# Key projections ahead of the Wv·Wo product, four key tiles by column halves, and key weights through two DMA queues

### What does this kernel compute?

```python
# x: 8 x 2048 x 512, all weights 512 x 512, fp32
q = softmax(x @ Wq, axis=-1)                  # over the features
k = softmax(x @ Wk, axis=-2)                  # over the tokens
ctx = (k.T @ (x @ Wv)) / sqrt(32)
x1 = layernorm(x + (q @ ctx / 512) @ Wo + bo)
w = int4_rounded(kernel)
out = layernorm(x1 + x1 @ w + bias + (x1 @ a) @ b)
```

### What was edited?

The walk starts with the key stage. The first four x tiles and Wk come first; Wk arrives as eight pieces (four chunks by two column halves), the left halves through ScalarE's DMA queue and the rest through SyncE's. `K_spread` computes the left half of the key columns for tiles 0 to 3, then the right half, in four PSUM banks. `VO(m)` follows key tile 4 + m, now with split pieces for m = 0 too. Splits, quantising and evictions move to other tiles of the walk.

```diff
-XT_LOADS = ((0, 1), (1, 2), (2, 4), (4, 8), (8, 12), (12, 16))
+FOLD_AT, FOLDED = 4, CH - FOLDS_FROM          # FOLDS_FROM = 0
+SPREAD = 4
+WQ_AT = {5: (0,), 6: (1,), 7: (2, 3)}
+QUANTISE_AT = (7, 11, 12, 13)
+VO_SPLIT_AT = (8, 9, 10, 14)
+A_SPLIT_AT, B_SCALED_AT, B_SPLIT_AT = 8, 13, 14
+XT_LOADS = ((0, 1), (1, 2), (2, 4), (4, 6), (6, 8), (8, 12), (12, 16))
 # walk
-    for m in range(CH):
-        step("VO", m)
-    for c in range(CH):
-        step("WK", c)
-    step("X", 0)
-    step("X", 1)
-    step("X", 2)
+    step("warm")
+    step("X", 0)
+    for c in range(CH):
+        step("WK", 0, c)
+    for t in range(1, SPREAD):
+        step("X", t)
+    for c in range(CH):
+        step("WK", 1, c)
+    step("K_spread")
     for t in range(TILES):
-        if t + 3 < TILES:
-            step("X", t + 3)
+        folds = FOLD_AT <= t < FOLD_AT + FOLDED
+        if t == 0:
+            step("X", SPREAD)
+        if t == FOLD_AT + FOLDED:
+            step("X", t + 1)
+        if t >= FOLD_AT + FOLDED and t + 2 < TILES:
+            step("X", t + 2)
+        if folds:
+            step("VO_pieces", FOLDS_FROM + t - FOLD_AT)
         step("K", t)
+        if folds:
+            step("X", t + 1)
+            step("VO", FOLDS_FROM + t - FOLD_AT)
...
 # SyncE
-                for m in range(CH):
-                    vo(m)
-                sp.dma_start(wk32, Wk.rearrange("(c p) n -> p c n", p=P)).then_inc(wk_loaded, 16)
                 xt(0)
                 xt(1)
                 xt(2)
+                for c in range(CH):
+                    sp.dma_start(wk32[:, c, HALVES[1]], Wk[chunk(c), HALVES[1]]).then_inc(wk_loaded[1][c], 16)
                 xt(3)
+                vo(0)
+                vo(1)
+                xt(4)
+                vo(2)
+                vo(3)
 # ScalarE
+            def setup():
+                for c in range(CH):
+                    nc.scalar.dma_start(wk32[:, c, HALVES[0]], Wk[chunk(c), HALVES[0]]).then_inc(wk_loaded[0][c], 16)
+            def WK(h, c):
+                act.wait_ge(wk_loaded[h][c], 16)
+                nc.scalar.activation(wk[:, HI, c, HALVES[h]], wk32[:, c, HALVES[h]], copy).then_inc(S["wk_high"], 1)
 # TensorE
             def VO(m):
                 if m == 0:
-                    warm()
-                    pe.wait_ge(vo_loaded[m], 16)
-                    for c in range(CH):
-                        mm(SUMS[c][:, :], vo32[:, m, WV, chunk(c)], vo32[:, m, WO, :], start=True, stop=False)
-                    return
+                    pe.wait_ge(S["k_stored"], SPREAD - 1)
+                pe.wait_ge(S["vop_low"], 2 * m + 2)
...
+            def K_spread():
+                for h, half in enumerate(HALVES):
+                    for t in range(SPREAD):
...
+                        if h == 0:
+                            pe.wait_ge(S["xt_high"], t + 1)
+                        last = product(KEYS[t][:, half], from_xp(t), lambda piece, c: wk[:, piece, c, half],
+                                       high_there, low_there, x_low_there)
+                        if h == 1:
+                            last.then_inc(S["k_psum"], 1)
```

More of the change, by code:

```diff
@@ L58 @@
 LATE_TURNED_AT = {7: 11, 8: 12, 9: 13, 10: 14, 11: 15}
-XT_LOADS = ((0, 1), (1, 2), (2, 4), (4, 8), (8, 12), (12, 16))
+FOLDS_FROM = 0
+FOLD_AT, FOLDED = 4, CH - FOLDS_FROM
[5 more added lines that the diff above has]
+XT_LOADS = ((0, 1), (1, 2), (2, 4), (4, 6), (6, 8), (8, 12), (12, 16))
 def load_of(t):
@@ L75, in walk @@
     step("setup")
-    for m in range(CH):
-        step("VO", m)
+    step("warm")
+    step("X", 0)
     for c in range(CH):
-        step("WK", c)
-    step("X", 0)
-    step("X", 1)
-    step("X", 2)
-    for t in range(TILES):
-        if t + 3 < TILES:
-            step("X", t + 3)
-        step("K", t)
[L90 to L96, removed]
-            step("a_split")
-        if t == 3 * CH:
+        step("WK", 0, c)
[4 more added lines that the diff above has]
+    step("K_spread")
+    for t in range(TILES):
+        folds = FOLD_AT <= t < FOLD_AT + FOLDED
[7 more added lines that the diff above has]
+            step("VO_pieces", FOLDS_FROM + t - FOLD_AT)
+        step("K", t)
+        if folds:
+            step("X", t + 1)
+            step("VO", FOLDS_FROM + t - FOLD_AT)
+        for c in WQ_AT.get(t, ()):
+            step("WQ", c)
+        if t in QUANTISE_AT:
+            step("quantise", QUANTISE_AT.index(t))
+        if t == A_SPLIT_AT:
+            step("a_split")
+        if t in VO_SPLIT_AT:
+            step("VO_split", VO_SPLIT_AT.index(t))
+        if t == B_SCALED_AT:
+            step("b_scaled")
+        if t == B_SPLIT_AT:
             step("b_split")
@@ L339, in build @@
         ATTN, FEED, LOW_RANK = TURN + SUMS[0:2], SUMS[3:4] + PROJ, SUMS[2]
+        KEYS = SUMS[0:3] + [PROJ[1]] + [PROJ[t % 2] for t in range(SPREAD, TILES)]
         LAST = FEED[(TILES - 1) % 3], ATTN[(TILES - 1) % 4]
@@ L351, in build @@
         vo_loaded = [sem(f"vo_loaded{m}") for m in range(CH)]
-        wk_loaded, wq_loaded, ffn_loaded, ab_loaded, bo_loaded = (
-            sem(f"{n}_loaded") for n in ("wk", "wq", "ffn", "ab", "bo"))
+        wk_loaded = [[sem(f"wk_loaded{h}_{c}") for c in range(CH)] for h in range(2)]
+        wq_loaded, ffn_loaded, ab_loaded, bo_loaded = (
+            sem(f"{n}_loaded") for n in ("wq", "ffn", "ab", "bo"))
         xt_loaded = [sem(f"xt_loaded{k}") for k in range(len(XT_LOADS))]
@@ L390, in setup @@
                 xt(2)
+                for c in range(CH):
+                    sp.dma_start(wk32[:, c, HALVES[1]], Wk[chunk(c), HALVES[1]]).then_inc(wk_loaded[1][c], 16)
                 xt(3)
+                vo(0)
[3 more added lines that the diff above has]
+                vo(3)
                 sp.dma_start(wq32, Wq.rearrange("(c p) n -> p c n", p=P)).then_inc(wq_loaded, 16)
-                xt(4)
                 sp.dma_start(a32, a6).then_inc(ab_loaded, 16)
@@ L397, in setup @@
                 xt(5)
+                xt(6)
                 sp.dma_start(bo_all[:, :], bo.rearrange("(a n) -> a n", a=1).broadcast_to([P, D])
@@ L512, in _, with VO_pieces @@
             copy, identity, exp = ACT.Copy, ACT.Identity, ACT.Exp
-            def VO(m):
-                if m == 0:
-                    return
+            def setup():
+                for c in range(CH):
+                    nc.scalar.dma_start(wk32[:, c, HALVES[0]], Wk[chunk(c), HALVES[0]]).then_inc(wk_loaded[0][c], 16)
+            def VO_pieces(m):
                 act.wait_ge(vo_loaded[m], 16)
@@ L519, in VO @@
                     nc.scalar.activation(vop[:, m, w, HI, :], vo32[:, m, w, :], copy).then_inc(S["vop_high"], 1)
-            def WK(c):
-                act.wait_ge(wk_loaded, 16)
-                nc.scalar.activation(wk[:, HI, c, :], wk32[:, c, :], copy).then_inc(S["wk_high"], 1)
+            def WK(h, c):
+                act.wait_ge(wk_loaded[h][c], 16)
+                nc.scalar.activation(wk[:, HI, c, HALVES[h]], wk32[:, c, HALVES[h]], copy).then_inc(S["wk_high"], 1)
             def X(t):
                 act.wait_ge(xt_loaded[load_of(t)], 16)
-                if t == TILES - 2 * CH:
-                    act.wait_ge(S["vo_psum"], CH - 1)
+                if t >= TILES - 2 * CH:
+                    act.wait_ge(S["vo_psum"], (t - (TILES - 2 * CH)) // 2 + 1)
                 nc.scalar.activation(xp[:, t, HI, :], rows[:, t, :], copy).then_inc(S["xt_high"], 1)
@@ L533, in K @@
                 act.wait_ge(S["k_psum"], t + 1)
-                if t >= TILES - CH:
+                if t < CH:
+                    act.wait_ge(S["wk_low"], CH + t + 1)
+                elif t < TILES - CH:
+                    act.wait_ge(S["vop_low"], 2 * ((t - CH) // 2 + 1))
+                else:
                     act.wait_ge(S["wq_high"], CH)
                     act.wait_ge(S["wq_low"], CH)
-                nc.scalar.activation(keys[:, t, :], PROJ[t % 2][:, :], copy).then_inc(S["k_stored"], 1)
+                nc.scalar.activation(keys[:, t, :], KEYS[t][:, :], copy).then_inc(S["k_stored"], 1)
             def VO_split(c):
-                act.wait_ge(S["vo_psum"], CH - 1)
+                act.wait_ge(S["vo_psum"], CH)
                 nc.scalar.activation(wvo[:, HI, c, :], SUMS[c][:, :], copy).then_inc(S["vo_high"], 1)
@@ L634, in N2 @@
                                      scale=stats2[:, t, 2:3]).then_inc(S["out_ready"], 1)
-            walk({"VO": VO, "WK": WK, "X": X, "K": K, "VO_split": VO_split, "a_split": a_split, "b_split": b_split,
+            walk({"setup": setup, "VO_pieces": VO_pieces, "WK": WK, "X": X, "K": K, "VO_split": VO_split, "a_split": a_split, "b_split": b_split,
                   "Uhigh": Uhigh, "WQ": WQ, "ffn_split": ffn_split, "Qx": Qx, "TP": TP, "W": W, "W1": W1, "KB": KB,
@@ L654, in setup, with VO_pieces, WK @@
                 V.memset(one_rows[LOW_ROWS, :], 0.0).then_inc(S["ones_set"], 1)
-            def VO(m):
-                if m == 0:
-                    return
+            def VO_pieces(m):
```

(55 more changed lines are left out.)

### Where does the old version spend its time?

The page is one execution under the profiler, slowest core; times in us unless marked ns, Lnnn a source line. Parts: engine busy times, 40 slices in busy tenths (PEclk is TensorE's granted clock), DMA queues, the critical chain, the costliest instruction groups (busy, mean ns, idle before and its releaser), DMA issues.

```text
span 254.3 us, 3417 instructions; the slowest of 8 cores (252.1 to 254.3 us)
## 1 busy us (share of the span) xinstructions
PE 244.7 (96%) x1097; PEld 199.7 (79%) x1097; DVE 178.6 (70%) x336; ACT 121.7 (48%) x217; POOL 83.4 (33%) x146
## 2 busy tenths in 40 slices
PE   4999999999999999999999999999999999999991
PEld 2488888888888888888888888888888888887780
DVE  0555678695567597777766557767978787889784
ACT  2563666422574557766544222435333454446641
POOL 1000034000062243343220001135556668667942
PEclk9999999999999999999999999999999999999998
DMA  6999999321004214222210203557455565454533
GB/s 158 287 322 324 310 320 316 89 64 65 0 0 132 74 43 132 74 86 83 82 40 6 84 0 99 162 159 240 128 153 153 142 187 170 151 165 136 195 124 124
DMA packets 32368, 35.47 MB, mean 139 GB/s; under 512 B 3328, under 2 KB 19840, under 8 KB 32352
## 3 DMA queue, kind: packets, MB, share of 16 engines
q1 hardware_dynamic: 27744, 26.88, 37.1%
q10 hardware_dynamic: 4608, 8.39, 8.7%
HBM read 22.68 MB, written 12.58 MB: 139 GB/s over the span
## 4 chain that ended last, share of the span: by engine, by line
PE 73%; DVE 9%; DMA 5%; POOL 3%; issue 3%; ACT 3%; SPq 1%; ACTq 0%; POOLq 0%; DVEq 0%
PE bank L879 15%; PE bank L881 15%; PE bank L880 15%; PE bank L943 6%; PE bank L945 6%; PE bank L944 6%; PE bank L1015 3%; DVE moments L812 2%; PE bank L899 2%; DMA keys<-in_WvTo 2%; DVE rows L831 2%; DVE x_turned L743 2%; POOL xp L481 2%; DMA turned<-x_turned 1%; ACT rows L626 1%
## 5 line engine op out<-in xcount | busy, mean ns | idle before, releaser
L471 POOL TENSOR_TENSOR keys<-keys,kmax 128x512 f32<-128x512 f32 x16 | 20.7, 1296 | 57.4 <-DVE xnp L646 24.2
L1015 PE MATMUL bank<-wk,xp 128*128 128x512 f32 (+1 forms) x136 | 32.0, 377 | 0.0
L1015 PEld LDWEIGHTS bank<-wk,xp 128*128 128x128 f32 x136 | 24.4, 188 | 4.5
L626 ACT ACTIVATE rows<-rows,stats 128x512 f32<-128x512 f32 x16 | 13.1, 816 | 29.9 <-POOL stats L493 29.2
L879 PE MATMUL bank<-wq,xp 128*128 128x512 f32 x64 | 25.1, 392 | 0.0
L879 PE MATMUL bank<-attn,xp 128*128 128x512 f32 x64 | 24.9, 390 | 0.0
L881 PE MATMUL bank<-wq,xp 128*128 128x512 f32 x64 | 24.9, 390 | 0.0
L880 PE MATMUL bank<-attn,xp 128*128 128x512 f32 x64 | 24.9, 390 | 0.0
L881 PE MATMUL bank<-attn,xp 128*128 128x512 f32 x64 | 24.9, 389 | 0.0
L880 PE MATMUL bank<-wq,xp 128*128 128x512 f32 x64 | 24.9, 389 | 0.0
L879 PE MATMUL bank<-wk,xp 128*128 128x512 f32 x64 | 24.9, 389 | 0.0
(11 more groups left out here) (125 smaller groups left out, 556.6 us busy)
## 6 DMA issues: line engine op xcount, KB each, us to landing
rows<-in_x SPq DMA_DIRECT2D x16, 256.0 KB, 8.9
turned<-ffn ACTq DMA_DIRECT2D x16, 256.0 KB, 2.0
ffn<-turned SPq DMA_DIRECT2D x64, 64.0 KB, 2.4
turned<-x_turned ACTq DMA_DIRECT2D x16, 256.0 KB, 2.9
keys<-turned SPq DMA_DIRECT2D x64, 64.0 KB, 2.6
out_dram<-rows SPq DMA_DIRECT2D x16, 256.0 KB, 2.6
rows<-in_xT SPq DMA_DIRECT2D x3, 1024.0 KB, 17.7
keys<-in_WvTo SPq DMA_DIRECT2D x4, 512.0 KB, 7.3
```

The costliest lines, as they stand in the source:

```text
L471: tt(keys[:, j, :], keys[:, j, :], kshift[:, :], ALU.subtract).then_inc(S["k_shifted"], 1)
L626: nc.scalar.activation(rows[:, t, :], rows[:, t, :], identity, bias=stats1[:, t, 3:4], scale=stats1[:, t, 2:3]).then_inc(S["x1_ready"], 1)
L1015: mm(bank[:, part], xp[:, t, piece, chunk(c)], ffn[:, HI, c, part], start=c == 0 and piece == HI, stop=False)
```

### How fast was the old version?

| what | value |
|---|---|
| times of three runs | 256.59, 276.66, 276.88 us |
| profiled execution, its own time | 256.8 us |
| its span on the slowest core | 254.3 us (cores: 252.1 to 254.3) |
| mean granted TensorE clock | 0.995 to 0.999 on all cores |
| TensorE busy | 244.7 us (96%) |
| VectorE, ScalarE, GpSimd busy | 178.6, 121.7, 83.4 us |
| DMA moved | 35.47 MB, mean 139 GB/s |

### What did the forecast say?

TensorE was taken to bound the kernel: start, spread, lower clock, gaps, Wv·Wo and twelve tiles sum to 63.1 us for the projection stage, against 62.6 before; with half of a possible 1 to 3 us off, 255.8 us, range 252.8 to 258.8.

### Faster or slower?

Change in run time: +2.1%.

| | before | after |
|---|---|---|
| times of six runs each, lowest to highest | 256.52 to 277.10 us | 261.03 to 295.03 us |
| median | 276.77 us | 261.88 us |
| ratio after to before | | 1.0209, interval 1.0137 to 1.0282 |
| profiled execution; its span | 256.8; 254.3 us | 261.03; 258.9 us |
| first query product, mean of the eight cores | 62.7 us | 67.2 us |

The ratio leaves out executions in which the cores of a die ran at a lower clock throughout (four of the six of before, near 277 us, and the one of 295.03 us), which is why it goes against the medians. The change makes the kernel some 2% slower.

A forecast was written before the change was run, and what follows sets the result against it.

The forecast's parts named there:

- the copies and their low pieces, chunk by chunk, cost about 1 us of gaps: Start of the projection stage: copying and splitting the weight chunks was to leave TensorE about 1 us of gaps.
- TensorE starts near 5.3 us: Kernel start: 384 KB estimated landed about 1 us sooner than 512 KB, then two copies; first product near 5.3 us.
- The lower clock is only moved: some 2 us lost, as before: TensorE's lower clock level at the start moves onto the key spread: about four us of it, some 2 us lost.
- The sum: End of the projection stage: 5.3 + 11.5 + 2 + 1 + 10.8 + 32.5 = 63.1 us; before, near 62.6 us.
- the full-width products: Projection stage behind the spread: Wv·Wo with 48 products, 10.8 us, and twelve key tiles, 32.5 us.
- a hoped-for 1 to 3 us: Projection stage: 1 to 3 us less if the clock rises sooner or there are no gaps; half of it weighed.
- The half-width products: Key spread: 96 products of 256 columns at 0.12 to 0.14 us each, 11.5 us at least against 10.8 full-width.
- The first step of Wv·Wo by pieces instead of fp32: Projection stage: m = 0, 4.91 us in plain fp32 before, joins the 48 piece products of Wv·Wo, 10.8 us together.
- the way named for a slower kernel: Key spread: gaps hold TensorE's lower clock, 96 products at 0.21 us, about 7 us more, 262 us; chance 0.07.

### Why was the prediction wrong?

The forecast was 255.8 us, within 252.8 to 258.8; the kernel took 261.88 us, 2.1% more than before.

**Where the loss lies.** The main cause is that TensorE was put to work on data that had not landed. Before, the first 512 KB gave it 4.91 us of fp32 products, the lower clock of the start included. After, each 128 KB piece of the left key weights gives it three products of 256 columns for the first tile, and the pieces came one by one because they shared the DMA engines with what the other queue moved: 1.76 MB by 11.2 us on core 1, x tiles and right halves first. The pieces were split at 5.71, 8.00, 10.11 and 11.16 us there. With the pieces sent through SyncE's queue, ahead of the second x tile, the kernel took 259.36 us; with SyncE held back until they had landed they were split in one go from 6.36 to 7.68 us, but the x tiles came late instead and the kernel took 260.91 us. With the pieces sent ahead and TensorE kept busy besides, it was 259.23 us, 0.55% over the kernel before on the same chip, where the changed kernel was 1.6% over it. When the left half also used the first x tile for all four tiles, so that it waited for no other (three tiles of keys are then wrong, the work is the same), it was 257.78 us, 0.33% over. So the wait for data, first the weight pieces and then the x tiles, with the lower pace that goes with it, is most of the loss: of the 4.5 us by which the query products came later, 0.6 are left.

**The step that failed first: "the copies and their low pieces, chunk by chunk, cost about 1 us of gaps".** On core 1 the first tile's left half took 6.42 us; 12 products at 0.213 us are 2.56 us, so gaps made 3.86 us. The step looked at the copies on ScalarE and VectorE and took the other three weight pieces for landed. For the copies alone it was large enough: with SyncE held back, where the pieces were there, the same 12 products took 3.18 us, 0.6 us of gaps. What it put at nothing was the wait for the second, third and fourth piece. It priced the first 384 KB alone, though two queues were issuing side by side and nothing in the change gave the pieces precedence. The Trainium skill states in "DMA: Bandwidth & Descriptors", section "Issuing engines are not separate DMA queues", that transfers from the scalar and the sync engine run on the same 16 DMA engines and interleave, and that a second issuer saves only the time to issue. The trace agrees: between 5 and 8 us SyncE's queue had 70.7% of the engines' time on core 1 and ScalarE's 24.8%; beside SyncE's stream the fourth piece was split at 11.16 us, without it all four were split by 7.68 us.

**"TensorE starts near 5.3 us".** It was 6.27 us on core 1, 1.0 us of the miss there, and 5.7 on the mean of the cores, where the kernel before starts at 5.0: the start did not come sooner. Fewer bytes were needed, but they came more slowly: 115 GB/s on the mean of the cores in the first 5 us, for 174 before. On four cores the start was 5.0 us: there the load of ScalarE's activation table, put off from 0.73 to 2.62 us by the issuing of four loads, ended at 3.9 us, and the first x tile, which had landed, was split right behind it. The earlier start is worth little by itself: with these loads moved to SyncE's queue TensorE started at 4.7 us on the mean, with more warming matmuls besides at 5.8, and the query products came at 64.9 and 64.8 us.

**"The lower clock is only moved: some 2 us lost, as before".** The mechanism was right. Counted by products it was mis-sized: 32 products at 0.213 instead of 0.12 us are 3.0 us on core 1. But the first 12 of them stood between waits. With matmuls put into the waits, and two more of them on zeros ahead of the first product, the query products came 2.2 us sooner on core 1, although the data came no sooner, and the kernel took 259.79 us. On core 0 the engine was already at full pace at 5.88 us, waited 2.00 us for the second weight piece, and the granted clock fell to 0.51 in the stretch from 10 to 15 us; with the waits filled it stayed at 1.00 there. The Trainium skill has this in "TensorE: Matmul & The Clock Gate", section "Loop structure matters more than you think": a long wait for DMA between matmuls makes the engine run at the lower clock. Core 0 agrees with it, with 0.51 behind a wait of 2.00 us.

**The sum.** 63.1 us forecast for the end of the stage, plus 0.97 for the start, 2.86 for the gaps, 0.98 for the clock and 0.47 for the full-width products (43.77 for 43.3 us) give 68.4; measured 68.41. The kernel before was reckoned at 62.6 us for the same point (it was 63.2), so the sum alone said 0.5 us slower, 257.3 us. The forecast took 1.5 us off that, all that half of a hoped-for 1 to 3 us can give, for which no row stood; that turned a small loss into a gain.

**What held.** The half-width products cost 0.120 us each, 64 of them in 7.69 us, as the last tile of the feed-forward had shown. The first step of Wv·Wo by pieces instead of fp32 did save 2.2 us. Behind the stage both kernels take the same within 0.4 us (190.8 before, 190.5 after, on the mean of the cores). And the way named for a slower kernel, gaps that hold the clock down, 262 us, is what happened in kind; it held for 32 products, not for 96, and the waits themselves, which it did not count, made up the rest. That its 262 us was also the time measured is luck.

**What stays open.** The runs do not separate how far the transfers would go under another split of the loads, say with the third and fourth x tile apart, nor why fewer bytes came in the first 5 us: pieces of half rows are one candidate, and every run of the new order has them.

### What carries over to other kernels?

When the order of the work at the start is changed, make a timetable by bytes: what must have landed for each product, and how much work each landed byte gives. Work that needs few bytes for a long time on TensorE, even in a costly number format, may be the best thing to start with while the queues are full. A second queue gave no more transfer rate here once the DMA engines were full (277 GB/s with one queue, 276 with two, from 5 to 10 us on the mean of the cores): what is wanted first has to be issued first. Holding everything else back is no cure by itself; here the wait moved to the x tiles.

### What did the runs show of the hardware?

A gap of 2.00 us on TensorE, between three products and the next three, with smaller ones behind it, was followed by a granted clock of 0.51 (5 us stretch from 10 to 15 us on core 0), and full pace came back only at 14.96 us. From 11.60 to 14.80 us 15 products followed each other without a gap, but 0.213 us apart instead of 0.12: 1.4 us more, on top of the waiting. The granted-clock column reported 1.00 on core 1 for stretches (10 to 15 us is one) in which the spacing of the products, 0.213 us for 256 columns, was that of 1.2 GHz; the spacing of equal products is the surer sign at the start of a kernel.
